# Three graph stages: VectorE's chains issued in another order

## What was changed

In all three stages each chain of VectorE is cut into pieces of one or a few operations, and the list of `run_steps` places a piece of one chain between two pieces of another, which belongs to another step. The operations and their operands stay, apart from these: in the edge stage the running maximum lives in the last column of `ST` itself instead of in `MH`, which takes away one small operation of VectorE and one copy of ScalarE for each step; ScalarE's exponentials go straight into the last two columns of `Wt`, which takes away a second copy; the logits' matmuls stand in a list entry of their own, ahead of the others; `state` runs 12 turns back instead of 11 and the scatter 13 instead of 12. In the first layer the join runs ahead of the short chain that works out `place`.

```diff
@@ class Chain
-    def at(self, base):
-        self.base, self.n = base, 0
+    def at(self, base, n=0):
+        self.base, self.n = base, n
         return self
-    def sync(self):
-        self.eng.wait_ge(self.sem, self.base + self.n)
+    def sync(self, n=None):
+        self.eng.wait_ge(self.sem, self.base + (self.n if n is None else n))
@@ gat_first, VectorE
-            run_steps(v, NB, [(5, args), (6, main), (3, leaky), (2, compare)], DEEP)
+            run_steps(v, NB, [(5, args_self), (2, compare), (5, args_both), (6, weigh_src), (5, top(0)), (6, weigh_dst), (5, top(1)), (6, weigh_one), (5, top(2)),
+                              (6, weigh_both), (5, top(3)), (6, decayed(0)), (5, args_out), (6, state(0)), (5, args_last), (6, decayed(1)), (3, leaky(0)),
+                              (6, state(1)), (6, decayed(2)), (3, leaky(1)), (6, state(2)), (6, decayed(3)), (6, state(3)), (6, total), (6, inverse),
+                              (6, divided), (6, biased)], DEEP)
+            join_vec(v, OJ[:, :, :])
 
             c = cp.at(0)
...
             assert c.n == K_PLACE
-            join_vec(v, OJ[:, :, :])
@@ gat_second, VectorE
-            run_steps(v, NB, [(1, carry), (5, args), (6, main)], DEEP)
+            run_steps(v, NB, [(5, args_self), (1, carry(0)), (5, args_both), (6, weigh_src), (5, top(0)), (1, carry(1)), (5, top(1)), (6, weigh_dst), (5, top(2)),
+                              (1, carry(2)), (5, top(3)), (6, weigh_one), (1, carry(3)), (5, args_out), (6, weigh_both), (5, args_last), (6, decayed(0)),
+                              (6, state(0)), (6, decayed(1)), (6, state(1)), (6, decayed(2)), (6, state(2)), (6, decayed(3)), (6, state(3)),
+                              (6, total), (6, inverse), (6, divided), (6, biased), (6, residual)], DEEP)
@@ edge_attention, VectorE: one piece of a chain as an example
+            def top(t):
+
+                def one(st):
+                    s, w, prev = st.slot, st.wslot, (st.wslot - 1) % DEEP
+                    c = ca.at(st.m * K_ARGS, t + 1)
+                    if t:
+                        c.sync()
+                    c.put(v.scalar_tensor_tensor(ST[:, w, t, HW:HS], ST[:, w, t - 1, HW:HS] if t else ST[:, prev, B - 1, HW:HS], NB_[:, s, t:t + 1],
+                                                 pL[0:EP, t:t + 1], ALU.add, ALU.max))
+                return one
...
-            run_steps(v, NB, [(10, args), (1, carry), (1, take), (3, centre), (5, scale), (11, main)], DEEP)
+            run_steps(v, NB, [(10, args_head), (12, state(0)), (10, top(0)), (3, centre(0)), (12, state(1)), (10, top(1)), (3, centre(1)),
+                              (12, state(2)), (10, top(2)), (3, centre(2)), (12, state(3)), (10, top(3)), (3, centre(3)), (12, total), (10, args_out),
+                              (3, centre(4)), (12, inverse), (10, args_last), (3, centre(5)), (12, divided), (1, carry(0)), (3, centre(6)), (12, gated),
+                              (1, carry(1)), (3, centre(7)), (5, polish(0)), (1, carry(2)), (3, centre_sums), (5, polish(1)), (1, carry(3)),
+                              (3, centre_mean), (5, polish(2)), (1, take(0)), (3, centre_spread), (1, carry_over), (5, scale), (1, take(1)),
+                              (3, centre_variance), (1, take(2)), (5, extras), (1, take(3)), (1, take(4)), (1, take(5)), (1, take(6)), (1, take(7)),
+                              (1, take_moments)], DEEP)
@@ edge_attention, TensorE, ScalarE and GpSimd
-            run_steps(pe, NB, [(7, turn), (8, project), (9, values)], DEEP)
+            run_steps(pe, NB, [(9, logits), (7, turn), (8, project), (9, values)], DEEP)
-                act.activation(XE[:, s], A[:, s], ACT.Exp).then_inc(exp_done, 1)
+                act.activation(Wt[:, s, :, C:HS], A[:, s], ACT.Exp).then_inc(exp_done, 1)
-                need(act, main_steps, (st.m - 1) * K_MAIN)
-                need(act, st_out[st.wslot], 16 * st.wk)
-                act.activation(ST[:, st.wslot, :, HW], MH[:, s, 1:B + 1], ACT.Copy)
-                act.activation(Wt[:, p, :, C], XE[:, s, 0], ACT.Copy)
-            run_steps(pool, NB, [(0, fetch), (12, write_rows)], DEEP)
+            run_steps(pool, NB, [(0, fetch), (13, write_rows)], DEEP)
```

More of the change, by code:

```diff
@@ L221, in mask_rows @@
     return last
[L224 to L229, removed]
 def gather(pool, to, table, index, last_row):
@@ L560, in args, with leaky, one, weigh_src @@
                 assert c.n == K_ARGS, c.n
[L562 to L570, removed]
+            def leaky(i):
+                def one(st):
+                    of = (pS, pD)[i]
+                    if i == 0:
+                        v.wait_ge(fifth_ready, st.m + 1)
+                    last = v.tensor_tensor(lr[:, st.slot % 2, i], of[:, 0:B * EP], lr[:, st.slot % 2, i], ALU.max)
+                    if i == 1:
+                        last.then_inc(lr_ready, 1)
+                return one
+            def weigh_src(st):
                 v.wait_ge(exp_done, st.m + 1)
@@ L580, in main @@
-                c.sync()
[L581 to L587, removed]
@@ L588, in main, with weigh_dst @@
-                state = ST[:, w].rearrange("p t h c -> p (t h) c")
-                c.put(v.scalar_tensor_tensor(den[:, p], state[:, :, C], 1e-16, state[:, :, C], ALU.add, ALU.max))
+                c.put(v.tensor_tensor(Wt[:, st.slot % 2, :, :, 0:C], pV[0:EP, :].rearrange("p (t h c) -> p t h c", t=B, h=H),
+                                      over(XE[:, st.slot, :, 0:H]), ALU.mult))
+            def weigh_dst(st):
+                c = cm.at(st.m * K_MAIN, 1)
+                c.put(v.tensor_tensor(W2[:, st.slot % 2].rearrange("p t (h c) -> p t h c", h=H), pU[0:EP, :].rearrange("p (t h c) -> p t h c", t=B, h=H),
+                                      over(XE[:, st.slot, :, H:2 * H]), ALU.mult))
@@ new lines, in weigh_one, with weigh_both, decayed, one @@
+            def weigh_one(st):
+                c = cm.at(st.m * K_MAIN, 2)
+                c.put(v.tensor_tensor(Wt[:, st.slot % 2, :, :, C], XE[:, st.slot, :, 0:H], XE[:, st.slot, :, H:2 * H], ALU.add))
+            def weigh_both(st):
+                p = st.slot % 2
+                c = cm.at(st.m * K_MAIN, 3)
+                c.sync(2)
+                c.put(v.tensor_tensor(Wt[:, p, :, :, 0:C], Wt[:, p, :, :, 0:C], W2[:, p].rearrange("p t (h c) -> p t h c", h=H), ALU.add))
+            def decayed(i):
+                def one(st):
+                    w, prev, t = st.wslot, (st.wslot - 1) % DEEP, i
+                    before = ST[:, w, i - 1] if i else ST[:, prev, B - 1]
+                    c = cm.at(st.m * K_MAIN, 4 + 2 * i)
+                    if i:
+                        c.sync()
+                    c.put(v.tensor_tensor(prod[:, :, :], before[:, :, 0:CW], XE[:, st.slot, t, 2 * H:3 * H].unsqueeze(2).to_broadcast([EP, H, CW]), ALU.mult))
+                return one
@@ new lines, in state, with one, total @@
+            def state(i):
+                def one(st):
+                    t = i
+                    c = cm.at(st.m * K_MAIN, 5 + 2 * i)
+                    c.sync()
+                    c.put(v.tensor_tensor(ST[:, st.wslot, t, :, 0:CW], prod[:, :, :], Wt[:, st.slot % 2, t], ALU.add))
+                return one
+            def total(st):
+                weights = ST[:, st.wslot].rearrange("p t h c -> p (t h) c")[:, :, C]
+                c = cm.at(st.m * K_MAIN, 4 + 2 * B)
+                c.sync()
+                c.put(v.scalar_tensor_tensor(den[:, st.slot % 2], weights, 1e-16, weights, ALU.add, ALU.max))
@@ L590, in main, with inverse, divided @@
+            def inverse(st):
+                c = cm.at(st.m * K_MAIN, 5 + 2 * B)
                 c.sync()
-                c.put(v.reciprocal(den[:, p], den[:, p]))
+                c.put(v.reciprocal(den[:, st.slot % 2], den[:, st.slot % 2]))
+            def divided(st):
+                s = st.slot
                 need(v, dr_out[s], 16 * st.k)
+                c = cm.at(st.m * K_MAIN, 6 + 2 * B)
                 c.sync()
-                c.put(v.tensor_tensor(O[:, s].rearrange("p t (h c) -> p (t h) c", h=H), state[:, :, 0:C],
-                                      den[:, p].unsqueeze(2).to_broadcast([EP, B * H, C]), ALU.mult))
+                c.put(v.tensor_tensor(O[:, s].rearrange("p t (h c) -> p (t h) c", h=H), ST[:, st.wslot].rearrange("p t h c -> p (t h) c")[:, :, 0:C],
+                                      den[:, s % 2].unsqueeze(2).to_broadcast([EP, B * H, C]), ALU.mult))
@@ L596, in main, with biased @@
+            def biased(st):
+                s = st.slot
+                c = cm.at(st.m * K_MAIN, 7 + 2 * B)
                 c.sync()
@@ L916, in _, with carry, one, lg @@
             ca, cm, ck = Chain(v, args_steps), Chain(v, main_steps), Chain(v, carry_steps)
-            def carry(st):
-                s, prev = st.slot, (st.slot - 1) % SLOTS
[L920 to L929, removed]
+            def carry(i):
+                def one(st):
```

(208 more changed lines are left out.)

113 lines of the change are left out of this document (56 added, 57 removed).

## The computation

```python
# x (100000,128); src, dst (50000,), dst sorted; float32
h = relu(layernorm(x))
for W_l, W_r, att, b in layers:              # two GATv2 layers, 4 heads of 32
    xl, xr = h @ W_l, h @ W_r                # the 50000 edges and a loop at each node
    e  = einsum('ehc,hc->eh', leaky_relu(xl[src] + xr[dst], 0.2), att)
    ex = exp(e - segment_max(e, dst)[dst])
    alpha = ex / (segment_sum(ex, dst)[dst] + 1e-16)
    h  = relu(segment_sum(alpha * xl[src], dst) + b)
x = x + h
h = layernorm(relu(layernorm(x)))            # the edge stage begins here
xi = relu(Q[dst] + K[src] + s_concat @ WS.T) # s_concat: differences of four columns
logits = xi @ w_a
alpha = exp(logits - max_per[dst]) / (denom[dst] + 1e-9)
z = zeros_like(x).at[dst].add(alpha * (V[src] + xi @ WE.T)) * (1 + gate)
y2 = y + ffn(layernorm(y))                   # y = relu(layernorm(x)) + z
out = x + y2 * squeeze(mean(y2))
```

## Where the time went without the edit

| what | of the profiled execution |
|---|---|
| its own time, span | 6596.84 us, 6595.1 us |
| busy over the span: PE, VectorE, ScalarE, GpSimd | 82%, 85%, 52%, 50% |
| first layer: about 800 to 1960 us; one turn of VectorE | 10.77 us |
| second layer: about 1980 to 3140 us; one turn of VectorE | 11.02 us |
| edge stage: about 3190 to 4580 us; one turn of VectorE | 13.95 us |
| granted TensorE clock in those stages | 0.96, 0.80, 0.64 to 0.75 |
| busy from 3800 to 4000 us: PE, VectorE, ScalarE | 160.2, 170.9, 159.7 us |
| busy from 2400 to 2600 us: PE, VectorE | 189.4, 175.0 us |
| last gather of the first layer's steps | issued at 1873.6 us |

### Its profile

One profiled execution on the slowest core, in us unless ns is written; L12 is line 12 of the kernel. 1 busy time (PEld: TensorE's weight loads), 2 busy tenths in 40 slices (PEclk: granted clock), 3 DMA queues, 4 the chain that ended last, 5 costly groups with the idle time before them and its releaser, 6 DMA issues. The chain is left out here.

```text
span 6595.1 us, 122681 instructions
## 1 busy us (share of the span) xinstructions
PE 5410.3 (82%) x24185; PEld 3635.9 (55%) x24185; DVE 5604.3 (85%) x22412; ACT 3459.7 (52%) x8649; POOL 3313.0 (50%) x3183
## 2 busy tenths in 40 slices
PE   5999899999969999998487887776999999999500
PEld 3555466666657777776366666664444444444200
DVE  6999778888877888888788888886999999999776
ACT  3666566666643233232688787885544555445300
POOL 1222377777737777776455555553344444444200
PEclk9999999999987887787677677776999999999855
DMA  6999867666644444443222222221222222222599
GB/s 216 365 362 362 309 204 219 215 213 214 212 133 137 134 134 132 132 135 108 61 74 71 70 70 71 71 69 59 101 95 95 95 98 98 95 95 95 186 402 391
DMA packets 781617, 1055.17 MB, mean 160 GB/s; under 512 B 230869, under 2 KB 387196, under 8 KB 781260
## 3 DMA queue, kind: packets, MB, share of 16 engines
q1 hardware_dynamic: 670956, 835.86, 37.8%
q0 software_dynamic: 82080, 164.62, 8.7%
q10 hardware_dynamic: 28224, 51.39, 2.0%
HBM read 494.48 MB, written 573.46 MB: 162 GB/s over the span
## 5 line engine op out<-in xcount | busy, mean ns | idle before, releaser
L1533 PE MATMUL f_pH<-f_hT,F1T 128*128 128x512 f32 x1568 | 706.4, 593 | 0.0
L1539 PE MATMUL f_pF<-f_GT,F2T 128*128 128x512 f32 x1568 | 705.3, 592 | 0.0
L1152 POOL DMA_INDIRECT tab_z<-e_O,e_OB x392 | 394.8, 1007 | 463.7 <-DVE e_O L1085 278.7
L1454 POOL TENSOR_TENSOR f_r<-f_vu,half 128x4 f32<-128x4 f32 x196 | 199.6, 1018 | 791.3 <-DVE f_vu L95 791.3
L1566 ACT ACTIVATE f_GT<-f_pH,fb 128x512 f32<-128x512 f32 x784 | 538.9, 687 | 100.7 <-PE f_pH L1533 98.4
L515 ACT ACTIVATE g_signs<-g_pF,g_FB 128x392 f32<-128x392 f32 x784 | 453.9, 586 | 254.6 <-PE g_pF L477 250.7
L796 POOL DMA_INDIRECT tab_x<-g_O,g_OB x392 | 404.9, 1033 | 201.5 <-issue 171.0
L2081 POOL TENSOR_TENSOR rstd<-vpe,half 128x4 f32<-128x4 f32 x196 | 205.4, 1048 | 566.2 <-DVE vpe L95 566.2
L1196 PE MATMUL e_pV<-WVT,e_hT 128*128 128x128 f32 x784 | 283.3, 461 | 236.4 <-DVE e_A L1371 236.4
L233 POOL DMA_INDIRECT g_XS<-tab_xx,g_IB x392 | 409.4, 1044 | 133.9 <-issue 119.7
L233 POOL DMA_INDIRECT g_XS<-tab_h,g_IB x392 | 414.7, 1058 | 121.9 <-issue 121.9
(11 more groups left out here) (478 smaller groups left out, 16549.5 us busy)
## 6 DMA issues: line engine op xcount, KB each, us to landing
tab_xx<-X SPq DMA_DIRECT2D x196, 512.0 KB, 4.7
tab_st<-g_ST SPq DMA_DIRECT2D x196, 272.0 KB, 3.4
X<-in_x SPq DMA_DIRECT2D x196, 256.0 KB, 4.6
tab_h<-H1N SPq DMA_DIRECT2D x196, 256.0 KB, 4.6
tab_x<-X SPq DMA_DIRECT2D x196, 256.0 KB, 4.8
tab_z<-g_zero SPq DMA_DIRECT2D x98, 512.0 KB
f_X<-tab_x SPq DMA_DIRECT2D x196, 256.0 KB, 2.7
f_Z<-tab_z SPq DMA_DIRECT2D x196, 256.0 KB, 2.9
```

Of the source, the lines that this page charges most:

```text
L1152: pool.indirect_dma_start(k.z_t[0:N, :], bass.IndirectOffsetOnAxis(OB[:, st.slot, t:t + 1], 0), O[:, st.slot, t], None, bounds_check=last_ ...
L1533: nc.tensor.matmul(pH[c][:, :], k.F1T[:, c], hT[:, st.slot % 2], start=True, stop=True).then_inc(up_done, 1)
L1539: last = nc.tensor.matmul(pF[:, :], k.F2T[:, c], GT[:, st.slot % 2, c], start=c == 0, stop=c == 3)
```

## On the chip

Change in run time: -4.5%.

The changed kernel takes 6296.14 us (median of four runs, 6287.59 to 6299.63) against 6595.35 us (median of four as well): 299 us or 4.5% less, ratio 0.9546 (95% interval 0.953 to 0.9563). The forecast was 6322 us, between 6260 and 6420.

What follows compares the result with a forecast made beforehand. VectorE's hand-offs were taken to pace the edge stage, with TensorE next at 11.3 us, and GpSimd's transfers to hold both layers. Savings of 235 + 12 + 26 = 273 us gave about 6322 us, between 6260 and 6420.

Steps and rivals of the forecast that it cites:

- about 25 hidden hand-offs: Edge stage: of about 31 VectorE hand-offs a turn some six stay bare; 25 x 0.12 = 3.0 us go.
- 235 us forecast: Edge stage: 2.5 us x 98 = 245 us less, with one turn of 11 us given back by the added lag.
- TensorE first at 11.3 us: Edge stage: TensorE without its 2.6 us wait needs 13.95 - 2.6 = 11.3 us, so the gain ends there.
- two terms that were both off: Edge stage: 2.5 us less in each of 98 turns, and 11 us given back for the added lag.
- the 245 of the forecast: Edge stage: turns of 11.4 to 11.5 us instead of 13.95, 2.5 us x 98 = 245 us less.
- The 11 us that it gave back for the added lag: Edge stage: the added lag costs one turn of 11 us, taken off the 245 us gain.
- 26 us forecast: Second layer: turn falls from 11.02 us to about 10.75; 0.27 x 98 = 26 us less.
- GpSimd's eight transfers hold the layer at 10.75 us: Second layer: VectorE could lose eleven hand-offs, 1.3 us a turn, but GpSimd's transfers hold the turn at about 10.75 us.
- 12 us less forecast: First layer: seven turns behind the last gather shorter by about 1.2 us each, join a few us earlier: 12 us.
- the turns therefore gain nothing: First layer: GpSimd issues eight gathers without a gap in 10.77 us, exactly VectorE's turn, so turns gain nothing.
- the way to the other side: Both layers: blocked chains, lower TensorE clock, turns 0.5 us longer, edge stage gains nothing: about 6705 us; slower 0.04.
- the seven last turns: First layer: the seven turns behind the last gather get shorter by about 1.2 us each.

## Afterwards

### Why the total came out right and some of its terms did not

The main cause of the 299 us is that VectorE's chains are woven in the edge stage. With that stage's list alone put back chain by chain, the kernel took 6541.32 us instead of 6296.14, and the stage 1405.8 us instead of 1167.2: 238.6 us by the order of issue, with the same operations.

**What a hand-off is worth.** The forecast read 0.12 us from the old trace: an independent small operation of VectorE starts 0.08 us after the last, a dependent one 0.20 us. It took about 25 hidden hand-offs, 3.0 us a turn, for VectorE alone, and had another engine end the gain earlier. The order gave 238.6 us over 98 turns, 2.43 us each, or some twenty hand-offs at 0.12 us. That agrees in kind; since another engine ended the gain, no run gives the price of one hand-off. The Trainium skill, page "VectorE: DVE Perf Modes", section "Rules for kernel authors", advises to minimise the number of operations, "not sems"; in its section "The DRAIN you can't avoid" a chain of eight copies took as long with a semaphore after each as with one at the end. Taken as a rule for these short operations, that would have made the new order worth nothing in the edge stage. Here the measurement decides against it.

**The edge stage, 235 us forecast, 255.5 measured.** That VectorE set the pace and TensorE waited for its arguments was right. What took over was named wrongly. The forecast put TensorE first at 11.3 us, ScalarE at about 11 and GpSimd at 10.77. In the new trace ScalarE works without a gap, 11.08 us a turn (782 of 800 us busy), and leaving 0.75 us of its work out brought the stage from 1167.2 to 1130.2 us. TensorE needed less than thought: it issues 50 matmuls in a turn, and by their number in 800 us (2850 before, 3556 after) it was busy 11.4 us a turn before and 9.3 after, with its granted clock at 0.70 and at 0.87 of full speed, the higher of its two levels for more of the time. Fewer pauses cannot be the whole reason: it still stood in 54 waits of 2.4 us, now for ScalarE, where it had stood 2.6 us in each of 65; and with the old order back it stood longer, 185.6 us in 54 waits, at a clock of 0.80. What raised the clock stays open.

The size came out of two terms that were both off. In the 70 turns from VectorE's 13th output to its 83rd the mean fell from 14.10 to 11.24 us, 2.9 us and not 2.5; the other 27 gained 1.6 each. From first to last output that is 13.32 to 10.81 us a turn, 244 us, by luck the 245 of the forecast. The 11 us that it gave back for the added lag did not show: what the stage takes ahead of the first output and behind the last went from 130.6 to 118.9 us. With the old order and the longer lag it took 139.4 us, so by that one run the lag and the smaller edits cost some 9 us there, and weaving took 20 off.

**The second layer, 26 us forecast, 64.4 measured.** Two readings failed. First, the old turn of 11.02 us was read from one pair of steps, while the mean from the layer's first step to its last was 11.26. `run_steps` makes a loop of eight turns, and VectorE stands idle for 3 us at its end. Timeline of VectorE before the change, where one body ends and the next begins:

```profile
2305.11 0.69 DVE L985 SCALAR_TENSOR_TENSOR g_O<-g_O,g_XR 128x512 f32<-128x512 f32 x1
2308.82 1.51 DVE L228 SCALAR_TENSOR_TENSOR g_XD<-g_XD,g_FB,g_DR 128x128 f32<-128x128 f32 x4 [3.02 <-issue]
```

The same place after it:

```profile
2311.31 0.69 DVE L1101 SCALAR_TENSOR_TENSOR g_O<-g_O,g_XR 128x512 f32<-128x512 f32 x1
2314.62 0.16 DVE L994 TENSOR_TENSOR g_MH<-g_MH 128x4 f32<-128x4 f32 x1 [2.61 <-issue]
```

The gap is still there, but an engine that is not the slowest makes it up: the new turns run 12.2, 9.2, 10.5, then 10.7 us. From first to last step of the layer the mean fell from 11.26 to 10.58 us, 0.68 x 97 = 66 us, where the forecast had 11.02 to 10.75. The Trainium skill, page "Advanced Engine Details and Errata", section "Control Flow Timing", has about 108 ns for a compare-and-branch; a jump alone would by an estimate from that cost 0.01 us a turn, and the trace shows 3 us in eight turns. What fills the 3 us was not tried. Second, the forecast had GpSimd's eight transfers hold the layer at 10.75 us. With one of the eight left out the layer took 1112.0 us against 1115.8, so GpSimd did not set it. TensorE does, by its trace: 600.00 of 600 us busy at a granted clock of 0.82. That is read and not shown, as no run took work from TensorE.

**The first layer, 12 us less forecast, 13.4 us more measured.** The step that failed was "the turns therefore gain nothing": from the layer's first step to its last they took 11.19 us on average before and 11.39 after, 0.2 us more each. GpSimd's spacing of 10.77 us, as long as VectorE's turn, was taken for the limit, but one gather fewer in each step left the layer at 1180.0 us (1179.1 with all eight). TensorE and ScalarE take turns there over one PSUM tile, and TensorE waits 0.84 to 0.92 us for ScalarE in each turn; that this loop sets the layer's pace is read and not shown. VectorE had room to spare, so weaving could only move its results. It moved the last of `args`, the chain that works out the exponentials' arguments, from 2.1 us behind its first operation to 4.2 and more, since pieces of other chains now stood between its own.

TensorE's logits, which share one tile with `args`, waited for it in the turns behind the loop's end (nine waits from 1000 to 1860 us, 7.3 us in all, up to 1.24 us), after which TensorE was at its lower clock for longer; how the loss divides between wait and clock was not separated. With `args` put first the layer took 1179.1 us, with the whole list as before 1177.3, woven 1199.2. So weaving lost 22 us. That is close to what the forecast had named as the way to the other side, chains that hold each other up and TensorE at its lower clock; it had 0.5 us a turn in both layers, and 0.2 in one came. Of the 12 us to be gained, the earlier join gave about 7; the seven last turns, forecast 1.2 us shorter each, took 70.4 us together after 70.8.

The total held since the errors cancelled, which is luck: 20 and 38 us too little in two stages, 25 too much in the first.

### What to carry to other kernels

Weave dependent chains where the engine that runs them sets the pace, and read beforehand which engine is next; here that was ScalarE at 11.08 us, with other waits close behind it (0.75 us less work a turn gave 0.36). Where the engine isn't the slowest, weaving has nothing to win and can delay what another engine waits for: keep the piece that is waited for together at the head of the list (1199 to 1179 us). Take a turn's length from a stage's first step to its last, or at least over a whole loop body, not from one pair of steps, and don't take an engine for the limit because it is evenly spaced: leave one of its operations out and look.

### What the runs showed of the hardware

In the second layer the profile shows no idle time of TensorE, and yet it was granted 0.82 of its clock. In the turn below, read in the kernel with seven transfers, the clock falls within the last of the small logits' matmuls (0.49 us for a pair that took 0.36), behind 3.3 us of products only 4 or 8 columns wide, with no pause before; the 128-column pairs behind it take 0.64 us, where pairs at full clock take 0.39. Rows of TensorE there:

```profile
2508.76 0.36 PE L914 MATMUL g_pL<-g_bent_att,g_lr 128*128 128x4 f32 x2
2508.98 0.49 PE L915 MATMUL g_pL<-g_bent_att,g_lr 128*128 128x4 f32 x2
2509.33 0.78 PE L901 MATMUL g_pV<-W2l,g_sdT 128*128 128x128 f32 x2
2509.90 0.64 PE L902 MATMUL g_pU<-W2l,g_sdT 128*128 128x128 f32 x2
```

What makes the clock fall there, and whether another order of matmuls would avoid it, was not tried.
